# Layer 0's quantised feed-forward: the norms go to ScalarE, two groups ahead; one wait moves; the loops are written out

**Trace summary.** The page is one execution under the profiler, slowest core; times in us unless marked ns, Lnnn a source line. Parts: engine busy times, 40 slices in busy tenths (PEclk is TensorE's granted clock), DMA queues, the critical chain, the costliest instruction groups (busy, mean ns, idle before and its releaser), DMA issues.

```text
span 1208.4 us, 17885 instructions
## 1 busy us (share of the span) xinstructions
PE 1049.8 (87%) x6318; PEld 638.6 (53%) x6318; DVE 767.8 (64%) x2233; ACT 473.1 (39%) x905; POOL 359.2 (30%) x399
## 2 busy tenths in 40 slices
PE   6879999988779996799999799999999997299980
PEld 5336666664544443633676455666644554167660
DVE  1757676768866667786686455665567777544334
ACT  1445555541014443255323233333244443065533
POOL 0060000001162245612244221200232765536661
PEclk9989999996559999599999899999999998599995
DMA  7083000003000000200001343334200101331116
GB/s 185 10 300 92 1 1 1 1 17 72 0 1 1 1 2 25 87 1 0 1 1 34 88 92 71 71 72 99 42 1 6 32 31 39 105 134 34 36 42 218
DMA packets 36164, 61.91 MB, mean 51 GB/s; under 512 B 5969, under 2 KB 20408, under 8 KB 34994
## 3 DMA queue, kind: packets, MB, share of 16 engines
q1 hardware_dynamic: 31474, 52.33, 15.9%
q0 software_dynamic: 4608, 8.50, 2.2%
HBM read 40.40 MB, written 21.45 MB: 51 GB/s over the span
## 4 chain that ended last, share of the span: by engine, by line
PE 58%; issue 16%; DVE 12%; ACT 4%; DMA 4%; POOL 3%; SPq 2%; DVEq 0%; POOLq 0%; ACTq 0%
PE bank L534 6%; PE bank L1156 5%; PE bank L412 5%; PE bank L455 5%; PE bank L1094 4%; PE bank L1167 3%; PE bank L597 3%; PE bank L441 2%; PE bank L448 2%; PE bank L1110 2%; DMA big_a<-gates 2%; DVE nmax L1957 2%; ACT att L1308 2%; PE bank L392 2%; PE bank L553 1%
## 5 line engine op out<-in xcount | busy, mean ns | idle before, releaser
L1094 PE MATMUL bank<-big_b 128*128 128x512 f32 x288 | 138.1, 604 | 0.0
L1957 DVE TENSOR_REDUCE nmax<-bank 128x16 f32<-128x1024 f32 x64 | 78.4, 1225 | 56.5 <-PE bank L540 38.0
L1619 POOL TENSOR_SCALAR xn<-xw,mean,rstd 128x128 f32<-128x128 f32 x64 | 50.6, 799 | 185.2 <-PE bank L515 91.7
L1506 ACT ACTIVATE att<-bank 128x512 f32<-128x512 f32 (+1 forms) x72 | 43.0, 597 | 145.0 <-PE bank L1094 144.6
L1787 POOL DMA_INDIRECT expert_outs<-big_a,big_b x80 | 77.8, 972 | 56.2 <-DVE big_a L2630 33.5
L1110 PEld LDWEIGHTS bank<-big_b,att 128*128 128x128 f32 (+1 forms) x576 | 74.1, 194 | 36.5 <-issue 19.3
L2502 DVE TENSOR_TENSOR att<-att,bank 128x512 f32<-128x512 f32 (+1 forms) x72 | 49.3, 684 | 61.6 <-PE bank L1110 59.0
L1110 PE MATMUL bank<-big_b,att 128*128 128x128 f32 (+1 forms) x576 | 79.5, 282 | 8.6 <-DVE att L2513 4.9
L1900 DVE SCALAR_TENSOR_TENSOR xw<-bank,tg,xw 128x128 f32<-128x128 f32 (+3 forms) x80 | 43.0, 538 | 57.2 <-PE bank L455 47.1
L1774 POOL DMA_INDIRECT expert_rows<-xw,big_b x64 | 63.2, 987 | 52.2 <-DVEq L2055 35.3
L1308 ACT ACTIVATE att<-bank 128x1024 f32<-128x1024 f32 x64 | 62.0, 1021 | 40.8 <-PE bank L576 40.8
(11 more groups left out here) (411 smaller groups left out, 2218.5 us busy)
## 6 DMA issues: line engine op xcount, KB each, us to landing
big_a<-gates SPq DMA_DIRECT2D x14, 1024.0 KB, 9.6
expert_rows<-big_b SPq DMA_DIRECT2D x1, 5240.0 KB, 20.4
expert_outs<-big_b SPq DMA_DIRECT2D x1, 4096.0 KB, 32.2
big_a<-expert_outs SPq DMA_DIRECT2D x6, 512.0 KB, 8.0
big_a<-expert_rows SPq DMA_DIRECT2D x1, 2620.0 KB, 14.8
xw<-in_x SPq DMA_DIRECT2D x1, 2048.0 KB, 11.0
big_a<-in_mask SPq DMA_DIRECT2D x2, 1024.0 KB, 12.5
big_b<-in_w_in SPq DMA_DIRECT2D x1, 2048.0 KB, 7.9
```

The costliest lines, as they stand in the source:

```text
L1094: mm = nc.tensor.matmul(bank[2 * (n % 3) + k][:, :], w13[:, k, c * 128:(c + 1) * 128], xnT_all[:, g * GW:(g + 1) * GW], start=True, stop=True)
L1619: ins = nc.gpsimd.tensor_scalar(xn[:, b % 2, j], x[:, t], mean[:, t:t + 1], rstd[:, t:t + 1], SUB, MUL)
L1957: nc.vector.tensor_reduce(nmax[:, j], psum[:, 2048:3072].rearrange("p (h t) -> p h t", t=T), AX.X, MAX, negate=True).then_inc(s.free, 1)
```

**Old kernel.**

- time of the profiled execution: 1210.54 us
- its span: 1208.4 us
- granted TensorE clock, mean over the span: 0.918
- PE busy: 1049.8 us, 87%
- DVE busy: 767.8 us, 64%
- ACT busy: 473.1 us, 39%
- POOL busy: 359.2 us, 30%

**Reference program.**

```python
x = x + jnp.tanh(g_ffn[0]) * _L0_ffn_ref(_layernorm(x, axis=-1), L0_ffn_weight, L0_ffn_bias, ...)

# _L0_ffn_ref quantises the activations and the weight like this, then multiplies and adds the bias
xb = x.reshape(-1, 32)
amax = jnp.max(jnp.abs(xb), axis=-1, keepdims=True)
e = jnp.floor(jnp.log2(jnp.maximum(amax, TINY)))
scale = jnp.exp2(e - 2.0) * jnp.exp2(range_scale * jnp.tanh(beta * delta))
q = round the clipped xb / scale (to -6..6) to the fp4 grid
y = scale * q
```

**Modification.** ScalarE now makes the norms, as x times `rstd` plus a shift, into one of two new buffers (`unrounded`, in scratch space of `att`). The shift, minus mean times `rstd`, is one more small step of VectorE, which raises `q_shift`. ScalarE makes groups 0 and 1 ahead of everything else that it has in this stage, and group g + 2 behind its copy of group g. VectorE's `group` waits for `q_normed` and has no norms of its own. In `quantise` the wait for the transposes stands behind the clip. All four loops are written out, so that addresses are constants.

```diff
+        unrounded = scratch(att, 2 * HT, 128, 2, TPG, D)
...
-                turn(0, first=True)
-                with pe.Fori(1, NG - 1) as g:
-                    turn(g)
-                turn(NG - 1, last=True)
+                for g in range(NG):
+                    turn(g, first=g == 0, last=g == NG - 1)
...
             def quantised_ffn():
+                def norms(g):
+                    if g > 1:
+                        act.wait_ge(q_done, g - 1)
+                    for j in range(TPG):
+                        t = TPG * g + j
+                        ins = nc.scalar.activation(unrounded[:, g % 2, j], x[:, t], ACT.Identity, bias=lnt[:, 2, t:t + 1],
+                                                   scale=rstd[:, t:t + 1])
+                    ins.then_inc(q_normed, 1)
+
+                act.wait_ge(q_shift, 1)
+                norms(0)
+                norms(1)
                 act.wait_ge(kernel0_mm, 8 + 2 * H + 1)
                 nc.scalar.copy(wq0T[:, :], bank[2][:, 0:128]).then_inc(kernel0_evac, 1)
                 similarity_tables()
-                with act.Fori(0, NG) as g:
+                for g in range(NG):
                     act.wait_ge(q_xT, g + 1)
                     nc.scalar.copy(xnT[:, 0], bank[0][:, :]).then_inc(q_xT_evac, 1)
+                    if g + 2 < NG:
+                        norms(g + 2)
...
-                with pool.Fori(0, NG) as g:
+                for g in range(NG):
                     pool.wait_ge(q_rounded, g + 1)
-                    blocks = [xn[:, k].rearrange("p j (n k) -> p (j n) k", k=32) for k in range(2)]
+                    blocks = [v.rearrange("p j (n k) -> p (j n) k", k=32) for v in (unrounded[:, g % 2], xn[:, 1])]
...
                 step(tensor_scalar(src, src, 6.0, -6.0, MIN, MAX))
-
+                if scaled is not None:
+                    dve.wait_ge(q_xT, scaled)
                 step(tensor_scalar(dst.bitcast(i32), src.bitcast(i32), 0x7F800000, None, ALU.bitwise_and))
...
-                    for j in range(TPG):
-                        ins = norm(xn[:, 0, j], TPG * g + j)
-                    step(ins)
-                    if not first:
-                        dve.wait_ge(q_xT, g)
-                    quantise(xn[:, 1].rearrange("p j d -> p (j d)"), xn[:, 0].rearrange("p j d -> p (j d)"), 16,
-                             deltas[:, 4:5]).then_inc(q_rounded, 1)
+                    dve.wait_ge(q_normed, g + 1)
+                    quantise(xn[:, 1].rearrange("p j d -> p (j d)"), unrounded[:, g % 2].rearrange("p j d -> p (j d)"), 16,
+                             deltas[:, 4:5], scaled=g or None).then_inc(q_rounded, 1)
...
-                def turn(g):
+                stt(lnt[:, 2], mean[:, :], -1.0, rstd[:, :], MUL, MUL).then_inc(q_shift, 1)
+                group(0)
+                for g in range(NG - 1):
                     group(g + 1)
                     output(g)
-
-                group(0, first=True)
-                step.loop(0, NG - 1, 11, turn)
```

More of the change, by code:

```diff
@@ L162, in flamingo_stack @@
         q_done, q_xT, q_xT_evac, q_o, q_o_read = sem("q_done"), sem("q_xT"), sem("q_xT_evac"), sem("q_o"), sem("q_o_read")
-        q_rounded = sem("q_rounded")
+        q_rounded, q_shift, q_normed = sem("q_rounded"), sem("q_shift"), sem("q_normed")
         keys_mm, keys_evac = sem("keys_mm"), sem("keys_evac")
@@ L2162, in narrow_attention, with quantise @@
                     layer1()
-            def quantise(dst, src, nblk, factor):
+            def quantise(dst, src, nblk, factor, scaled=None):
                 blocks = src.rearrange("p (n k) -> p n k", k=32)
@@ L2194, in quantised_ffn, with group @@
             def quantised_ffn():
-                def group(g, first=False):
-                    if first:
+                def group(g):
+                    if g == 0:
                         dve.wait_ge(weights_ready, 2)
```

**Predicted.** A 17.79 us dependency cycle per two turns, with VectorE nearly full, was taken as the bound; less 1.15, 0.53 and 0.23, plus 0.04, it is 15.92. The stage gains 5.9 us, giving 1207.3 us, range 1202 to 1211.5.

**Outcome.** New time over old: 0.9916, so faster.

The changed kernel takes 1203.41 us (median of 5 executions, 1199.34 to 1203.85), the kernel before 1213.77 us beside it (5 executions, 1210.53 to 1215.72). The ratio is 0.9916, with a 95% interval of 0.989 to 0.9942. Its profiled execution took 1202.17 us with a span of 1200.4. Between the two profiled executions that is 8.4 us less, between the medians 10.4.

A forecast was written before the change was run, and what follows sets the result against it.

The forecast's parts named there:

- The mechanism in the stage: Layer 0's feed-forward: shorter dependency cycles between engines bring its end, and the tail behind it, 5.9 us earlier.
- The lower bound of "about 1203": Whole kernel: fast end of the likeliest case, a gain of 9 us; that case, 4 to 9 us, had chance 0.69.
- The ring: Feed-forward turns: dependency cycle through VectorE, GpSimd, TensorE and ScalarE, serving every second group; 17.79 us falls to 15.92, 7.96 per turn.
- The terms for norms and loop gap: VectorE's part of the two-turn cycle: one set of norms with its step, 1.15 us, and one loop gap, 0.53, go.
- the term for constant addresses: VectorE's output plus statistics: written-out form takes 1.66 us instead of 1.89, 0.23 us less per two-turn cycle.
- TensorE close behind: Feed-forward turns: TensorE alone needs 7.65 us, only 0.3 under the 7.96 turn, so it does not decide.
- about half of the relief counted: VectorE's turn: of 1.87 us relieved (8.72 to 6.85) only half counts, its share entering the cycle once in two turns.
- The start: First group: ScalarE's norms make the block maximum 0.83 us late, at 274.60; matmuls end at 288.19 (before 287.09).
- The end: Behind the last group: mask work still holds VectorE's moments, whole tail 5.9 us earlier; if not held, up to 1.4 more.
- The moved wait and `q_normed`: VectorE's waits for transposes (now behind the clip) and ScalarE's norms: the move worth nothing by itself, the norms cost nothing.
- The clock: TensorE in the feed-forward: stays at 0.50 from 282 to 355; rival, full clock returns, 1200.4 us, chance 0.05.
- What it gains the kernel keeps.: Feed-forward stage: later stages start when it is done and nothing in it waits for a transfer, so its gain stays.

The follow-up runs named there:

- the third comparison: The changed kernel, nothing edited, timed once more beside the kernel before: 1200.79 us, ratio 0.9911.
- the bias first: Changed kernel with the bias as one 1x512 product ahead of TensorE's wait for ScalarE's copy, instead of four behind it: 1199.55 us, ratio 0.9886 to the kernel before.
- the first norms on VectorE: Changed kernel with the bias as one product ahead of the copy, and group 0's norms by VectorE again: 1197.34 us, ratio 0.9896 to the kernel before.

**Why the prediction was right, point by point.**

The time came as forecast, inside the range of 1202 to 1211.5, 3.9 us under the point (1203.41 against 1207.3), and the interval of the ratio lies wholly under 0.997, the 0.3% that I had set as the least to be told from no change. The mechanism in the stage was right to 0.4 us (6.26 us, forecast 5.9). That the time as a whole fell inside the range is partly luck: 4 of its 10.4 us are not in the stage, which the forecast had as the only source, and the third comparison's 1200.79 would have lain under the range. The lower bound of "about 1203" was also a slip: 1210.54 - 9 is 1201.5.

- **The ring.** Forecast 15.92, measured 15.65. The terms for norms and loop gap stand; what was too small is the term for constant addresses. I took only the 0.23 us between output and statistics from the earlier trace rows; the time between the end of the matmuls and the output (0.13) and the step behind the statistics (0.12: I had added 0.04, and it starts 0.08 before their row ends) belong to it too, and the run with written-out loops alone shows both without ScalarE's norms. A hundredth or two is left.
- **TensorE close behind.** Forecast 7.65 us; every second turn is now TensorE's: VectorE waits for matmuls in every turn, and the turns alternate at 7.58, in which the transposes stand directly behind matmuls, and 8.07, in which TensorE waits 0.42 us for GpSimd. Taking load off TensorE moved the turn to 6.69, VectorE's own work, which I had at 6.85. VectorE's own work fell from 8.72 to 6.69 us and the turn from 8.90 to 7.83: about half of the relief counted, as forecast.
- **The start.** Block maximum at 274.60 forecast, 274.62 measured. The matmuls' end 288.19 forecast, about 288.74 measured: the transposes ran at the lower clock too, 1.12 us where I had 0.66. Which part of the start still runs at 2.4 GHz differs from run to run, also of one kernel: the first transposes took 1.12 us in the changed kernel's first profile and 0.68 in its third, 0.66 in the kernel before's first and 1.11 in its third. The table work behind ScalarE's eight norms cost TensorE nothing that the rows show (277.32, as 277.30 before).
- **The end.** VectorE's moments are held by the mask work as forecast (1.32 and 0.57 us), less than before (2.09 and 0.57). The stage gives 6.26 us, forecast 5.9; over three profiles each, from the last output row but one ahead of the stage to the norms of layer 1, it took 83.7, 84.5, 84.5 us before and 77.4, 77.4, 77.0 after: 6.95 us.
- **The moved wait and `q_normed`.** Worth nothing in the turns, cost nothing: shown by the run with the wait put back, and by the absence of a wait for ScalarE.
- **The clock.** At 0.50 in the whole stage, as forecast, with TensorE busy for nine tenths of it (46.7 of 52 us). The rule of the Trainium skill (TensorE: Matmul & The Clock Gate, the section on the HAM clock gate), by which sustained matmul activity brings the full clock, again disagrees with these rows. One stretch of one run goes with it: with the bias first TensorE was busy without a gap from 275 us on (4.00 of 4.00 us in 275 to 279, in 279 to 283 and in 283 to 287), and the granted clock was 0.98 from 289 to 290 and 1.00 to 292, and 0.50 again from 293, after TensorE had stood idle.
- **"What it gains the kernel keeps."** This sentence was too small. Between the medians the kernel gained 10.4, 7.6 and 11.1 us in three comparisons, the stage gives 6.3 to 7. What the runs show of the rest: the code's form is not its cause, since the changed kernel with 11 delay steps, whose stage is as long as before (84.6 us), is back at the time before (1.0015). The length behind the stage goes with how long TensorE has the lower clock there. In the fourteen profiles that is 115 to 137 us, and a straight line through them gives 0.38 us for each one of them (correlation 0.89); the kernel before has 125 to 137, the changed one 120 to 124. In the timed executions (time at 1.2 GHz taken as twice span times one less the mean clock) 51 of the kernel before have 206.5 us in the mean and 1211.9 us of time, 17 of the changed one 192.6 and 1202.0. Of the 13.9 us between them 6.7 (69.4 and 62.7, means of three profiles each) are in the stage, as part of its having grown shorter, and 7.2 outside it. At 0.28 us for each (the line within the 51) to 0.38, these are 2.0 to 2.7 us, and with the stage's 6.95 they make up 9.0 to 9.7 of the 9.9. This is a rough estimate, and an association.

What makes the clock's time outside the stage differ stays open. That an earlier arrival brings less of it is not borne out by the kernel that arrives earliest, with the first norms on VectorE: its stage gives 15.6 us against the mean of the kernel before, but its six executions have 143 us of lower clock outside the stage against 134 beside them, and in the mean only 13.0 us less time. With the loops alone it is the other way: 4.3 us in the stage, 133 us against 140 outside, 7.9 us less time. No run here set the clock with the arrival held.

**What to carry to other kernels.**

Read from the timeline the ring that closes over a group, and count what each engine would need alone. An edit that relieves one engine pays only as far as the next bound, and the wait rows name it. Here that is TensorE, whose four one-row bias products per turn could be one, started before the activations are there: 6 us more of the stage, though the time fell by less, from ratios of 0.991 to 0.993 to 0.9886. Writing out a short loop takes away more than the gap that shows as "issue": here another 0.46 us a ring lay between one row's end and the next one's start. When several edits are made at once, time the plain one alone: here writing out the loops gave more of the stage than moving the norms. Profile the same kernel two or three times before explaining a difference of a few us far from the edit.

**What the hardware showed beyond that.**

- A turn of the loops cost 0.53 us as VectorE's "issue" and another 0.46 us in places that no wait names (the ring of the run with all loops written out is 0.99 us shorter).
- A product of one row cost TensorE as much as one of 128 rows (0.79 us for two records of L808, 0.80 for two of L807), and alternating the two kinds cost more: the eight products of a turn took 5.86 us at 1.2 GHz, 0.73 each, while the four of 128 rows in a row take 2.08, 0.52 each, and one bias product of 512 columns 2.07.
- With TensorE busy for 46.7 of 52 us the clock stayed at 0.50, and with it busy for 21 of 45 as well; with the bias first (32 of 45) the mean was 0.54, with the clock up from 289 to 292 only.
- One and the same kernel took 859.2 to 864.4 us over the same instructions, with the transfer of `gates` at 10.4 to 13.3 us in the chain. The work ahead of the stage took 263.2 to 266.8 us, with 3.4 to 10.3 us at the lower clock.
